# Graph attention in three layers: 64-row transposes, a new order of each phase, the mask added on VectorE, one bank normalised on GpSimd

## The chip, the cores and the metric

The kernel runs on one core of one Trainium2 chip. The metric is the device time of one execution in microseconds (us), as the median of several runs. The core has five engines with a queue each: TensorE (PE; its weight loads are shown apart as PEld), VectorE (DVE), ScalarE (ACT), GpSimd (POOL) and SyncE (SP), which issues the transfers here. They run side by side and wait for one another by semaphores only.

## The reference

128 graphs of 128 nodes with 256 features pass through three layers of masked attention and one layer of another kind, each with a residual and a layer norm. The change touches the three attention layers alone:

```python
q = split_heads(x @ Wq); k = split_heads(x @ Wk); v = split_heads(x @ Wv)   # 4 heads of 64
sim = jnp.einsum('bhid,bhjd->bhij', q, k) * scale
sim = jnp.where(adjacency_mask[:, None, :, :], sim, neg)
attn = jax.nn.softmax(sim, axis=-1)
out = jnp.einsum('bhij,bhjd->bhid', attn, v)
...
x = _layernorm(x + (out @ Wo + bo), axis=-1)
```

## The kernel before

**Tiling.** Two graphs (GB = 2) make one item, a square of 128 rows by 512 columns in every stage. Two streams of items run interleaved (s = 0, 1; each with four PSUM banks of its own, SC0, SC1, WK0 and WK1). A layer has 32 iterations of two items, so the three layers have 96 iterations and 192 items; then the fourth layer (`graph`, lines 602 to 714 on TensorE) follows, in 32 iterations.

**Phases.** Every engine has a function `attention` with the order of its work written out by hand. It runs two phases, one for each stream. In a phase of stream s the items are: `now` of stream s (its second half is done: weighted values, output projection, residual), `nxt` of stream s (its first half: transposed x, q, k and v), and `ending` of the other stream (its scores and softmax). An item thus begins in one phase of its stream, has its softmax in the phase of the other stream, and ends in the next phase of its own.

**TensorE in a phase** (lines 558 to 575): `transpose_x` (four 128x128 transposes of x into SC1), `scores` of the other stream (two bf16 matmuls of identity by `mask_add` put the mask into SC0 and SC1, line 518; then eight matmuls of 64 rows, recorded as 16, are added to it, line 525, in pairs that take the upper and the lower 64 rows), `weighted_values` (line 547), `project_qk` (24 matmuls, line 464, q into WK1, k into WK0), `project_out` (12 matmuls into SC1), `project_v` (12 into SC0), and at the end `transpose_probs` of the other stream (eight 128x128 transposes, line 535, four into WK0 and four into WK1).

**VectorE in a phase** (lines 979 to 1000): `pt0` (WK0 to SBUF), `split_lo` (low part of x transposed), `maxima` of the two banks from PSUM (line 939), `statistics` (line 971), `normalise` bank 0 (reciprocal and product, line 948), `ot_lo` (line 958), `normalise` bank 1, `k_out` (line 934), `residual` (line 966).

**ScalarE in a phase** (lines 789 to 808): `pt1` (WK1 to SBUF), `split_hi`, `exps` of bank 0 (four exponentials from PSUM, each with its row sum; line 765), `ot_hi`, `exps` of bank 1, `q_out`, `rstd_of`, `v_out`.

**GpSimd in a phase** (lines 389 to 397): `mask_term` (mask words to a bf16 term, line 361), `norm_rows` (line 385), `add_bias` (line 368). The SP queue loads x and the mask and stores the result; its code is not touched.

**Which waits matter here.** `project_qk` waits for both parts of x transposed, `weighted_values` for `pt0` and `pt1`, `project_out` for `ot_hi` and `ot_lo`, `scores` for q, k and v of its item, its mask term, and for the residual of the item before in the same stream. All waits are on counts of semaphores that grow by one for each item.

## Time and profile before

| | |
|---|---|
| median of 3 runs | 2928.45 us (2922.9 to 2930.23) |
| profiled execution | 2928.63 us |
| its span, first to last instruction | 2926.8 us (1.83 us less) |
| granted TensorE clock, mean over the span | 0.992 |
| busy share of the span: PE, DVE, ACT, POOL | 97%, 73%, 66%, 28% |

The profile is of one execution. A busy TensorE means that at least one matmul is under way; matmuls overlap, so their mean duration is longer than the distance between their starts. A time beside a line counts what the engine needed for instructions of that line; "idle before" is time in which the engine had nothing to run ahead of them, with the instruction that ended it.

### The profile page before, as it was taken

The numbers are of one execution on the slowest core, as the hardware profiler recorded it, in microseconds if no ns is written. First come the engines' busy times: TensorE is split into PE (matmuls) and PEld (weight loads), VectorE is DVE, ScalarE is ACT, GpSimd is POOL, SyncE is SP. The second block draws the span as 40 slices with busy tenths as digits, with TensorE's granted clock in tenths as the row PEclk, the third lists the DMA queues.
The fourth block names the chain that finished last, engine by engine and source line by source line (L and its number), as shares of the span: only waits on it lengthen the run. The fifth ranks groups of instructions, "written<-read, shape, count | busy, mean of one in ns | idle before, by whom it ended". The sixth has DMA issues, their size and how long they took to land.

```text
span 2926.8 us, 87166 instructions
## 1 busy us (share of the span) xinstructions
PE 2840.7 (97%) x29612; PEld 2560.9 (87%) x29612; DVE 2132.8 (73%) x6042; ACT 1930.4 (66%) x7425; POOL 809.3 (28%) x1357
## 2 busy tenths in 40 slices
PE   8999999999999999999999999979999999999997
PEld 7999999989999999989999999968888888888886
DVE  5777777777777777777777777747777777777776
ACT  4556556556556556555655655638888888888886
POOL 2322322322332332332232232211222222222222
PEclk9999999999999999999999999989999999999998
DMA  2111111112111111122111111111111111111111
GB/s 75 55 59 53 55 59 53 56 59 70 53 58 56 53 58 56 53 60 75 53 57 57 53 57 57 53 46 53 55 54 55 56 56 56 56 56 56 55 54 37
DMA packets 231533, 164.67 MB, mean 56 GB/s; under 512 B 79312, under 2 KB 231504, under 8 KB 231504
## 3 DMA queue, kind: packets, MB, share of 16 engines
q1 hardware_dynamic: 231504, 164.31, 18.7%
q8 instruction: 15, 0.25, 0.0%
q14 instruction: 14, 0.11, 0.0%
HBM read 97.14 MB, written 67.11 MB: 56 GB/s over the span
## 4 chain that ended last, share of the span: by engine, by line
PE 94%; DVE 2%; ACT 2%; issue 1%; DMA 0%; ACTq 0%; POOL 0%; POOLq 0%; DVEq 0%; SPq 0%
PE psum L464 53%; PE psum L525 7%; PE psum L547 7%; PE psum L535 6%; PE psum L651 5%; PE psum L659 4%; PE psum L472 3%; PE psum L518 3%; PE psum L643 2%; PE psum L623 2%; DVE xt_lo L927 2%; ACT xt_hi L747 1%; PE psum L682 1%; ACT probs_all L854 0%; PE psum L586 0%
## 5 line engine op out<-in xcount | busy, mean ns | idle before, releaser
L765 ACT ACTIVATE probs_all<-psum,neg_max 128x128 f32<-128x128 f32 x1536 | 546.5, 381 | 328.6 <-DVE neg_max L939 328.6
L464 PE MATMUL psum<-xt_hi,w_hi 128*128 128x256 f32 x2304 | 500.5, 299 | 41.6 <-DVE xt_lo L927 41.6
L385 POOL TENSOR_SCALAR x_new<-y_sum,neg_mean,rstd 128x256 f32<-128x256 f32 x512 | 311.5, 616 | 590.5 <-ACT rstd L787 590.5
L464 PE MATMUL psum<-xt_hi,w_lo 128*128 128x256 f32 x2304 | 462.4, 282 | 0.0
L464 PE MATMUL psum<-xt_lo,w_hi 128*128 128x256 f32 x2304 | 462.2, 282 | 0.0
L464 PEld LDWEIGHTS psum<-xt_hi,w_hi 128*128 128x128 f32 x2304 | 351.9, 189 | 97.7 <-ACT xt_hi L747 53.2
L854 ACT ACTIVATE probs_all<-psum,neg_max 128x128 f32<-128x128 f32 x1024 | 365.8, 390 | 21.6 <-DVE neg_max L1060 21.6
L759 ACT ACTIVATE v_rows<-psum 128x512 f32<-128x512 f32 x192 | 114.8, 598 | 389.8 <-PE psum L464 389.8
L464 PEld LDWEIGHTS psum<-xt_lo,w_hi 128*128 128x128 f32 x2304 | 355.9, 189 | 0.0
L464 PEld LDWEIGHTS psum<-xt_hi,w_lo 128*128 128x128 f32 x2304 | 355.1, 189 | 0.0
L765 ACT ACTIVATION_READ_ACCUMULATOR probs_all<-psum,neg_max 128x1 f32 x1536 | 339.0, 221 | 0.0
L927 DVE TENSOR_TENSOR xt_lo<-psum,xt_hi 128x512 fp32r<-128x512 f32 x256 | 177.0, 692 | 214.2 <-ACT xt_hi L747 214.0
L953 DVE COPY probs_t_all<-psum 128x512 f32<-128x512 f32 x192 | 132.6, 691 | 217.4 <-PE psum L535 217.4
L948 DVE TENSOR_TENSOR probs_all<-probs_all,rcp 128x512 f32<-128x512 f32 x384 | 268.0, 698 | 13.2
L939 DVE TENSOR_REDUCE neg_max<-psum 128x4 f32<-128x512 f32 x384 | 247.3, 686 | 40.4 <-PE psum L525 40.4
L378 POOL TENSOR_SCALAR neg_mean<-mean_var 128x2 f32<-128x2 f32 x256 | 49.1, 192 | 815.9 <-DVE mean_var L976 815.9
L1070 DVE SCALAR_TENSOR_TENSOR probs_all<-psum,probs_all 128x128 f32<-128x128 f32 x1024 | 247.8, 287 | 22.8 <-ACT probs_all L854 13.4
L525 PEld LDWEIGHTS psum<-kt,qt 64*128 64x128 f32 x3072 | 186.3, 187 | 81.4 <-issue 81.4
L368 POOL TENSOR_TENSOR x_keep<-stage,bias_rows 128x512 f32<-128x512 f32 x192 | 246.3, 1283 | 40.7 <-DVE y_sum L966 16.5
L420 POOL TENSOR_TENSOR y_sum<-probs_all,x_keep 128x512 f32<-128x512 f32 x64 | 81.5, 1273 | 619.2 <-DVE probs_all L1099 619.2
L854 ACT ACTIVATION_READ_ACCUMULATOR probs_all<-psum,neg_max 128x1 f32 x1024 | 236.1, 231 | 0.0
L971 DVE BATCH_NORM_STATS2 bn<-y_sum 128x6 f32<-128x256 f32 x512 | 190.7, 414 | 51.5 <-POOL y_sum L420 51.4
(99 smaller groups left out, 6584.8 us busy)
## 6 DMA issues: line engine op xcount, KB each, us to landing
x_mid<-x_new SPq DMA_DIRECT2D x192, 256.0 KB, 2.1
stage<-x_mid SPq DMA_DIRECT2D x192, 256.0 KB, 2.6
stage<-in_x SPq DMA_DIRECT2D x64, 256.0 KB, 2.6
x_keep<-x_mid SPq DMA_DIRECT2D x64, 256.0 KB, 2.7
out<-x_new SPq DMA_DIRECT2D x64, 256.0 KB, 2.1
mask_words<-in_adj SPq DMA_DIRECT2D x256, 32.0 KB, 2.2
raw_w<-in_attn_w SPq DMA_DIRECT2D x3, 1024.0 KB, 5.7
raw_w<-in_gcn_w SPq DMA_DIRECT2D x1, 1024.0 KB, 5.8
```

Source lines behind the costliest of these rows:

```text
L368: pool.tensor_tensor(x_keep[s][:].rearrange("p (b f) -> p b f", b=GB), stage[s][:], bias_rows[:].unsqueeze(1).to_broadcast([P, GB, D]), AL ...
L385: last = pool.tensor_scalar(x_new[s][:, b * D:(b + 1) * D], y_sum[s][:, b * D:(b + 1) * D], neg_mean[s][:, b:b + 1], rstd[s][:, b:b + 1], ...
L464: last = pe.matmul(dst, left[a](c), right[b](c), start=(k == 0), stop=(k == n - 1))
L525: last = pe.matmul(psum[s][:, SC0 + r, o:o + N], qt[s][rows, c, b * N:(b + 1) * N], kt[s][rows, c, b * N:(b + 1) * N], start=False, stop=T ...
L547: last = pe.matmul(psum[s][r * DH:(r + 1) * DH, SC0, o:o + N], v_rows[s][:, v:v + DH], probs_t[s][:, r, c * GB + b, :], start=True, stop=True)
L765: last = act.activation(probs[s][:, b, h, :], psum[s][:, SC0 + b, h * N:(h + 1) * N], ACT.Exp, bias=neg_max[s][:, b * H + h:b * H + h + 1] ...
L854: last = act.activation(probs[s][:, p, i, :], psum[s][:, 2 * p + q, b * N:(b + 1) * N], ACT.Exp, bias=neg_max[s][:, p * 4 + i:p * 4 + i + ...
L927: dve.tensor_tensor(xt[s][LO][:].rearrange("p c n -> p (c n)"), psum[s][:, bank, :], xt[s][HI][:].rearrange("p c n -> p (c n)").bitcast(F3 ...
L939: dve.tensor_reduce(neg_max[s][:, b * H:(b + 1) * H], psum[s][:, SC0 + b, :].rearrange("p (h j) -> p h j", h=H), AX_X, ALU.max, negate=Tru ...
L948: dve.tensor_tensor(probs[s][:, b], probs[s][:, b], r.unsqueeze(2).to_broadcast([P, H, N]), ALU.mult) \
L971: last = dve.bn_stats(bn[s][:, b, :], y_sum[s][:, b * D:(b + 1) * D])
L1070: last = dve.scalar_tensor_tensor(probs[s][:, p, i, :], psum[s][:, 2 * p + q, o:o + N], THRESHOLD, probs[s][:, p, i, :], ALU.is_gt, ALU.mu ...
```

## The change

- **64-row transposes.** In the attention layers each 128x128 transpose becomes two of 64 rows (`transpose_half`): rows 0 to 63 go to one bank, rows 64 to 127 to the next, each against a 64x64 part of the identity. `transpose_x` makes 8 instead of 4 (into SC0 and SC1), `transpose_probs` 16 instead of 8 (into WK0 and WK1). The copies out of PSUM read and write halves of 64 columns in turn (`halves`), in as many instructions as before.
- **Mask.** The two mask matmuls go. VectorE adds `mask_add` to each bank of scores on its way from PSUM to `probs` in SBUF, and takes the maxima from there. The exponentials read and write `probs` in SBUF.
- **Division of work.** GpSimd multiplies bank 0 of the probabilities by the reciprocals; VectorE still does bank 1. ScalarE copies k out instead of VectorE.
- **Orders.** TensorE does `transpose_probs` of `now` behind `transpose_x`, ahead of `scores`, not at the end of the phase before. ScalarE, VectorE and GpSimd have new orders, and `q_out` and `v_out` run a phase later than they did. k is in SC0 and v in WK0 now. Two new semaphores, `x_seen` and `probs_seen`, are counted up by TensorE and waited for by nobody.

The diff, with lines of context, the credits of semaphores at the start, and blank lines left out:

```diff
@@ -151,6 +151,10 @@
+        HP = P // 2
...
+        def halves(flat_ap):
+            return flat_ap.rearrange("p (g a i) -> p a g i", a=2, i=HP)
@@ -182,8 +186,10 @@
+        masked_ready = [sems(f"masked{b}_ready") for b in range(GB)]
...
+        x_seen, probs_seen = sems("x_seen"), sems("probs_seen")
@@ -356,10 +362,15 @@
-                pool.wait_ge(scores_psum[s], freed)
+                pool.wait_ge(max_ready[1][s], freed)
...
+            def normalise(it, s):
+                pool.wait_ge(rcp_ready[0][s], it + FULL)
+                pool.tensor_tensor(probs[s][:, 0], probs[s][:, 0], rcp[s][:, 0:H].unsqueeze(2).to_broadcast([P, H, N]),
+                                   ALU.mult).then_inc(probs_ready[0][s], 1)
@@ -387,8 +398,9 @@
-                for s, other, summed in ((0, 1, before), (1, 0, now)):
+                for s, other, ending, summed in ((0, 1, now, before), (1, 0, nxt, now)):
+                    if ending is not None:
+                        normalise(ending, other)
@@ -429,7 +441,7 @@
-                pool.wait_ge(scores_psum[s], ATTN_ITS + FREED)
+                pool.wait_ge(max_ready[1][s], ATTN_ITS + FREED)
@@ -490,50 +502,59 @@
+            def transpose_half(s, bank, o, rows, a):
...
+                half = slice(a * HP, (a + 1) * HP)
+                return pe.transpose(psum[s][:, bank + a, o * HP:(o + 1) * HP], rows[half], ident[half, half])
...
-                transpose_rows(s, SC1, stage[s]).then_inc(xt_psum[s], 1)
+                for r in range(RG):
+                    pe.wait_ge(masked_ready[r][s], it + FREED)
+                pe.sem_inc(x_seen[s], 1)
+                for b in range(GB):
+                    for c in range(DC):
+                        for a in range(2):
+                            last = transpose_half(s, SC0, c * GB + b, stage[s][:, b, c * P:(c + 1) * P], a)
+                last.then_inc(xt_psum[s], 1)
...
-                project_t(s, WK0, WK).then_inc(k_psum[s], 1)
+                project_t(s, SC0, WK).then_inc(k_psum[s], 1)
...
-                project_rows(s, SC0, xt[s], WV).then_inc(v_psum[s], 1)
+                project_rows(s, WK0, xt[s], WV).then_inc(v_psum[s], 1)
...
-                pe.wait_ge(mask_ready[s], it + FULL)
...
-                pe.wait_ge(v_ready[s], it + FULL)
...
-                for r in range(RG):
-                    pe.matmul(psum[s][:, SC0 + r, :].rearrange("p (c b j) -> p c b j", c=DC, b=GB), ident_bf[:],
-                              mask_add[s][:].unsqueeze(1).to_broadcast([P, DC, GB, N]), start=True, stop=True)
...
-                                             kt[s][rows, c, b * N:(b + 1) * N],
-                                             start=False, stop=True, skip_group_check=True)
+                                             kt[s][rows, c, b * N:(b + 1) * N], start=True, stop=True)
...
-                for b in range(GB):
-                    pe.wait_ge(probs_ready[b][s], it + FULL)
+                pe.wait_ge(v_ready[s], it + FULL)
+                for r in range(RG):
+                    pe.wait_ge(probs_ready[r][s], it + FULL)
+                    pe.sem_inc(probs_seen[s], 1)
...
-                        last = pe.transpose(psum[s][:, WK0 + b, h * N:(h + 1) * N], probs[s][:, b, h, :], ident[:])
-                    last.then_inc(pt_psum[b][s], 1)
+                        last = [transpose_half(s, WK0, r * H + h, probs[s][:, r, h, :], a) for a in range(2)]
+                for a in range(2):
+                    last[a].then_inc(pt_psum[a][s], 1)
@@ -544,7 +565,7 @@
-                            last = pe.matmul(psum[s][r * DH:(r + 1) * DH, SC0, o:o + N], v_rows[s][:, v:v + DH],
+                            last = pe.matmul(psum[s][r * DH:(r + 1) * DH, WK0, o:o + N], v_rows[s][:, v:v + DH],
@@ -556,11 +577,11 @@
+                    if now is not None:
+                        transpose_probs(now, s)
@@ -571,8 +592,6 @@
-                    if ending is not None:
-                        transpose_probs(ending, other)
@@ -747,35 +766,47 @@
+            def split_halves_hi(it, s):
+                act.wait_ge(xt_psum[s], it + FULL)
+                act.wait_ge(v_psum[s], it + FREED)
+                act.activation(halves(xt[s][HI][:].rearrange("p c n -> p (c n)")),
+                               psum[s][:, SC0:SC0 + 2, 0:GB * P].rearrange("p a (g i) -> p a g i", i=HP), ACT.Copy) \
+                   .then_inc(xt_hi_ready[s], 1)
...
+            def k_out(it, s):
+                act.wait_ge(k_psum[s], it + FULL)
+                act.wait_ge(scores_psum[s], it + FREED)
+                act.activation(flat["k"][s], psum[s][:, SC0, :], ACT.Copy).then_inc(k_ready[s], 1)
...
-                act.activation(v_rows[s][:], psum[s][:, SC0, :], ACT.Copy).then_inc(v_ready[s], 1)
+                act.activation(v_rows[s][:], psum[s][:, WK0, :], ACT.Copy).then_inc(v_ready[s], 1)
...
-                act.wait_ge(pt_psum[b][s], it + FREED)
...
-                    last = act.activation(probs[s][:, b, h, :], psum[s][:, SC0 + b, h * N:(h + 1) * N], ACT.Exp,
+                    last = act.activation(probs[s][:, b, h, :], probs[s][:, b, h, :], ACT.Exp,
...
-                act.activation(probs_t[s][:, 1].rearrange("p h i -> p (h i)"), psum[s][:, WK1, :], ACT.Copy) \
+                act.activation(halves(probs_t_all[:, s, 0])[:, 1], psum[s][:, WK1, :].rearrange("p (g i) -> p g i", i=HP),
+                               ACT.Copy) \
...
-                act.activation(ot[s][HI][:].rearrange("p c n -> p (c n)"), psum[s][:, SC0, :], ACT.Copy) \
+                act.activation(ot[s][HI][:].rearrange("p c n -> p (c n)"), psum[s][:, WK0, :], ACT.Copy) \
@@ -787,25 +818,22 @@
+                    if ending is not None:
+                        q_out(ending, other)
+                    if nxt is not None:
+                        split_halves_hi(nxt, s)
...
-                    if nxt is not None:
-                        split_hi(nxt, s, SC1)
+                        ot_hi(now, s)
...
-                    if now is not None:
-                        ot_hi(now, s)
-                    if ending is not None:
...
-                    if nxt is not None:
-                        q_out(nxt, s)
+                        v_out(ending, other)
+                    if nxt is not None:
+                        k_out(nxt, s)
...
-                    if nxt is not None:
-                        v_out(nxt, s)
@@ -928,34 +956,43 @@
-            def k_out(it, s):
-                dve.wait_ge(k_psum[s], it + FULL)
-                dve.wait_ge(scores_psum[s], it + FREED)
-                dve.tensor_copy(flat["k"][s], psum[s][:, WK0, :]).then_inc(k_ready[s], 1)
+            def split_halves_lo(it, s):
+                dve.wait_ge(xt_hi_ready[s], it + FULL)
+                dve.tensor_tensor(halves(xt[s][LO][:].rearrange("p c n -> p (c n)")),
+                                  psum[s][:, SC0:SC0 + 2, 0:GB * P].rearrange("p a (g i) -> p a g i", i=HP),
+                                  halves(xt[s][HI][:].rearrange("p c n -> p (c n)")).bitcast(F32), ALU.subtract) \
+                   .then_inc(xt_lo_ready[s], 1)
...
+                dve.wait_ge(mask_ready[s], it + FULL)
+                dve.wait_ge(pt_psum[1][s], it + FREED)
+                dve.tensor_tensor(probs_all[:, s, b * GF:(b + 1) * GF].rearrange("p (c f) -> p c f", c=DC),
+                                  psum[s][:, SC0 + b, :].rearrange("p (c f) -> p c f", c=DC),
+                                  mask_add[s][:].rearrange("p b j -> p (b j)").unsqueeze(1).to_broadcast([P, DC, GB * N]),
+                                  ALU.add).then_inc(masked_ready[b][s], 1)
+                dve.wait_ge(masked_ready[b][s], it + FULL)
...
-                dve.tensor_reduce(neg_max[s][:, b * H:(b + 1) * H],
-                                  psum[s][:, SC0 + b, :].rearrange("p (h j) -> p h j", h=H),
+                dve.tensor_reduce(neg_max[s][:, b * H:(b + 1) * H], probs[s][:, b],
...
-                dve.wait_ge(rcp_ready[b][s], it + FULL)
-                dve.tensor_tensor(probs[s][:, b], probs[s][:, b], r.unsqueeze(2).to_broadcast([P, H, N]), ALU.mult) \
-                   .then_inc(probs_ready[b][s], 1)
+                if b == 1:
+                    dve.wait_ge(rcp_ready[b][s], it + FULL)
+                    dve.tensor_tensor(probs[s][:, b], probs[s][:, b], r.unsqueeze(2).to_broadcast([P, H, N]), ALU.mult) \
+                       .then_inc(probs_ready[b][s], 1)
...
-                dve.tensor_copy(probs_t[s][:, 0].rearrange("p h i -> p (h i)"), psum[s][:, WK0, :]) \
+                dve.tensor_copy(halves(probs_t_all[:, s, 0])[:, 0], psum[s][:, WK0, :].rearrange("p (g i) -> p g i", i=HP)) \
...
-                dve.tensor_tensor(ot[s][LO][:].rearrange("p c n -> p (c n)"), psum[s][:, SC0, :],
+                dve.tensor_tensor(ot[s][LO][:].rearrange("p c n -> p (c n)"), psum[s][:, WK0, :],
@@ -977,25 +1014,22 @@
-                        split_lo(nxt, s, SC1)
+                        split_halves_lo(nxt, s)
...
+                    if now is not None:
+                        ot_lo(now, s)
+                    if ending is not None:
+                        normalise(ending, other, 0)
...
-                        normalise(ending, other, 0)
-                    if now is not None:
-                        ot_lo(now, s)
-                    if ending is not None:
...
-                    if nxt is not None:
-                        k_out(nxt, s)
```

## Rows read from the trace of the kernel before

**Rows 1.** Page: busy time of each engine; chain that ended last, by engine.

```profile
PE 2840.7 (97%) x29612; PEld 2560.9 (87%) x29612; DVE 2132.8 (73%) x6042; ACT 1930.4 (66%) x7425; POOL 809.3 (28%) x1357
...
PE 94%; DVE 2%; ACT 2%; issue 1%; DMA 0%; ACTq 0%; POOL 0%; POOLq 0%; DVEq 0%; SPq 0%
```

**Rows 2.** Chain by time, 1000 to 1050 us: start, length, what.

```profile
1014.85 0.87 PE psum L535 x8
...
1024.76 0.87 PE psum L535 x8
...
1034.81 0.87 PE psum L535 x8
```

**Rows 3.** Busy time of each engine, 1000 to 1100 us.

```profile
1000.00:1100.00 100.00, 99.71 (x945) 91.07 (x944) 72.03 (x153) 59.69 (x232) 29.71 (x51) 1.00 0.18 56
```

**Rows 4.** Timeline of TensorE, one turn of phases: start, length, engine, line.

```profile
1004.64 1.03 PE L535 MATMUL psum<-ident,probs_all 128*128 128x128 f32 x8
1005.52 0.60 PE L472 MATMUL psum<-ident,stage 128*128 128x128 f32 x4
1005.95 0.59 PE L518 MATMUL psum<-mask_add,ident_bf 128*128 128x512 bf16 x2
1006.48 1.16 PE L525 MATMUL psum<-kt,qt 64*128 64x128 f32 x16
1007.57 1.09 PE L547 MATMUL psum<-probs_t_all,v_rows 128*64 128x128 f32 x16
1008.59 0.50 PE L464 MATMUL psum<-xt_hi,w_hi 128*128 128x256 f32 x2
```

**Rows 5.** Timeline of TensorE in the fourth layer.

```profile
2407.06 0.73 PE L651 MATMUL psum<-kt,qt 32*128 32x128 f32 x16
2407.61 0.62 PE L651 MATMUL psum<-m_rows 32*128 32x128 f32 x16
2408.16 0.50 PE L464 MATMUL psum<-xt_hi,w_hi 128*128 128x256 f32 x2
```

**Rows 6.** Weight loads by line, whole span: count, busy, mean ns, idle before.

```profile
L525 PEld LDWEIGHTS psum<-kt,qt 64*128 64x128 f32 x3072 | 186.3, 187 | 81.4 <-issue 81.4
L535 PEld LDWEIGHTS psum<-ident,probs_all 128*128 128x128 f32 x1536 | 173.0, 141 | 0.0
L547 PEld LDWEIGHTS psum<-probs_t_all,v_rows 128*64 128x64 f32 x3072 | 164.5, 137 | 27.0 <-DVE probs_t_all L953 4.1
...
L672 PEld LDWEIGHTS psum<-probs_t_all,v_rows 128*32 128x32 f32 x2048 | 52.4, 110 | 11.5 <-issue 11.1 <-DVE probs_t_all L1077 0.2
```

**Rows 7.** Groups by line, whole span: DVE, ACT and POOL.

```profile
L948 DVE TENSOR_TENSOR probs_all<-probs_all,rcp 128x512 f32<-128x512 f32 x384 | 268.0, 698 | 13.2
...
L927 DVE TENSOR_TENSOR xt_lo<-psum,xt_hi 128x512 fp32r<-128x512 f32 x256 | 177.0, 692 | 214.2 <-ACT xt_hi L747 214.0
...
L747 ACT ACTIVATE xt_hi<-psum 128x512 fp32r<-128x512 f32 x256 | 151.7, 593 | 23.6 <-PE psum L472 23.6
L821 ACT ACTIVATE square<-m_rows 128x512 f32<-128x512 f32 x64 | 40.5, 633 | 2.0
...
L368 POOL TENSOR_TENSOR x_keep<-stage,bias_rows 128x512 f32<-128x512 f32 x192 | 246.3, 1283 | 40.7 <-DVE y_sum L966 16.5 <-issue 8.1
```

**Rows 8.** Timeline of all engines, the same turn of phases.

```profile
1005.28 0.69 DVE L953 COPY probs_t_all<-psum 128x512 f32<-128x512 f32 x1 [1.17 <-PE psum L535]
...
1007.77 1.29 DVE L939 TENSOR_REDUCE neg_max<-psum 128x4 f32<-128x512 f32 x2 [0.25 <-PE psum L525]
...
1010.44 0.39 ACT L765 ACTIVATE probs_all<-psum,neg_max 128x128 f32<-128x128 f32 x1
...
1010.93 0.68 DVE L958 TENSOR_TENSOR ot_lo<-psum,ot_hi 128x512 fp32r<-128x512 f32 x1
...
1011.74 0.30 PEld L464 LDWEIGHTS psum<-w_hi,ot_hi 128*128 128x128 f32 x2 [0.24 <-issue]
...
1011.81 0.64 ACT L753 ACTIVATE qt<-psum 128x512 f32<-128x512 f32 x1
```

More of the change, by code:

```diff
@@ L339, in _ @@
         def _(pool):
-            credit(pool, mask_ready, x_keep_ready, keep_ready, neg_mean_ready, x_done)
+            credit(pool, mask_ready, probs_ready[0], x_keep_ready, keep_ready, neg_mean_ready, x_done)
             pool.memset(ident[:], 0.0).then_inc(const_ready, 1)
@@ L741, in _ @@
             credit(act, xt_hi_ready, v_ready, *exp_ready, pt_ready[1], ot_hi_ready, log_ready, rstd_ready,
-                   m_ready, sq_ready, ss_log_ready, inv_norm_ready, out_t_ready, q_ready, gt_ready[1])
+                   m_ready, sq_ready, ss_log_ready, inv_norm_ready, out_t_ready, q_ready, k_ready, gt_ready[1])
             def split_hi(it, s, bank):
@@ L921, in _ @@
         def _(dve):
-            credit(dve, xt_lo_ready, *max_ready, *rcp_ready, *probs_ready, pt_ready[0], ot_lo_ready, y_ready, bn_ready,
-                   mv_ready, n_ready, k_ready, *gate_ready, gt_ready[0], scale_step, scaled_ready)
+            credit(dve, xt_lo_ready, *masked_ready, *max_ready, *rcp_ready, probs_ready[1], pt_ready[0], ot_lo_ready, y_ready, bn_ready,
+                   mv_ready, n_ready, *gate_ready, gt_ready[0], scale_step, scaled_ready)
             def split_lo(it, s, bank):
```

## The prediction, made before the changed kernel was run

> **What bounds the kernel now.** I read the page first, for the engine that bounds it. TensorE is busy 97% of the span and makes up 94% of the chain that ended last; VectorE stands at 73% and ScalarE at 66% [rows 1]. Idle time of the others thus costs nothing so far. Then the chain in order of time, for the length of a phase: the transposes of the probabilities begin at 1014.85, 1024.76 and 1034.81 us, so the two phases of an iteration take 9.91 and 10.05 us, 9.98 on average [rows 2]. There are 192 phases, 1916 us of the 2928.63 of the profiled execution. What the change does to that execution is 192 times what it does to 9.98 us; the fourth layer keeps its instructions. The profiled execution and the median of the runs, 2928.45, differ by 0.01%, so the sum stands for both. From the windows I took each engine's work in a phase (a tenth of the stretch is 10.02 phases): VectorE 7.19 us, ScalarE 5.96, GpSimd 2.97 [rows 3]. The timeline gave the parts of a phase on TensorE as distances between starts, since busy lengths overlap [rows 4], and the other engines' dates around the waits [rows 8].
>
> **What leaves TensorE.** By starts [rows 4]: the eight transposes of probabilities take 1005.52 - 1004.64 = 0.88 us, the four of x 0.43, the mask matmuls 0.53 (with the wait ahead of the scores, below). Scores take 1.09 and weighted values 1.02. The remaining 9.98 - 3.95 = 6.03 us are 48 matmuls of projections, 3.02 for the 24 of q and k. Projections, scores and weighted values stay as they are. So 0.88 + 0.43 + 0.53 = 1.84 us go out of each phase.
>
> **What comes in.** 24 half transposes, each with 64 rows of weights, 128 columns of weights and 64 moving columns. No row shows one, so I bound the distance p between two.
> - From below: a whole transpose takes 0.88 / 8 = 0.110 us. Half the moving columns, with two halves side by side in the array, make a quarter: p = 0.0275 us.
> - From above, if they pair: as the scores, which have 64 rows too, but twice the moving columns: 1.09 / 16 = 0.068 us.
> - The 32-row matmuls of the fourth layer run four side by side and make 32 starts in 2408.16 - 2407.06 = 1.10 us, 0.034 each [rows 5]. Their weights have 128 columns as well, and they show that TensorE starts one load and one matmul this often. Four groups of rows side by side over 128 moving columns need as much array time per start as two over 64. This is the nearest row by far, and it holds a change of tile shape too; I take p = 0.031, midway between 0.0275 and 0.034. The 24 cost 0.74 us.
>
> Where the shape of the tiles changes there is a bubble: the weight loads of the scores stand idle for 81.4 us over 192 phases, 0.42 each, behind the mask matmuls, where all other loads run ahead [rows 6]. 16 starts at the pace of two side by side (0.110 / 2) are 0.88 us; the scores take 1.09 and the weighted values 1.02, so a run of small tiles costs 0.14 to 0.21 on top. Before, the shape changes ahead of scores, of weighted values and of q. After, it changes ahead of `transpose_x` (behind `project_v`), of weighted values and of q: the same number, but the one ahead of the scores went out with the mask's 0.53. So 0.15 comes back (0.10 to 0.21).
>
> Sum for a phase: 1.84 - 0.74 - 0.15 = 0.95 us less, 9.03 us. Over 192 phases 182 us: 2928.63 - 182 = 2747 us. With p and the bubble at the ends that I hold likely (24 x 0.0275 + 0.10 and 24 x 0.034 + 0.21) it is 2721 and 2773 us. With p = 0.068 and 0.21 exactly 1.84 comes in, and nothing is gained.
>
> **The two counts without a waiter.** `x_seen` and `probs_seen` put three semaphore instructions in a phase, and the trace before has none in a steady phase. The first stands at a change of shape, where TensorE drains anyway. If each of the other two drained it, they would cost up to the bubble, 2 x 0.15 x 192 = 58 us. TensorE's sequencer runs ahead of the array elsewhere (weight loads have no idle time between transposes [rows 6]), so I take nothing and keep 58 for the range.
>
> **VectorE.** Two additions of the mask from PSUM come in (0.69 each, as `xt_lo`, which also reads one PSUM and one SBUF operand [rows 7]); a product (0.70) and k's copy (0.69, as `pt0` [rows 8]) go out. 7.19 + 1.38 - 1.39 = 7.18 of 9.03 us: it doesn't become the bound by its sum. But the order matters. `project_out` waits for `ot_lo`, and ahead of `ot_lo` now stand `pt0`, `xt_lo`, mask, maximum, mask, maximum. Take the end of the probability transposes as zero. `pt0` starts about 0.20 later (four transposes end at 1004.64 + 0.44, it starts at 1005.28 [rows 4, 8]). Two independent instructions are 0.65 us apart (two maxima in 1.29 [rows 8]); one that waits for the one ahead of it adds the 0.69 and about 0.03 (13.2 us idle over 384 products [rows 7]). So 0.20 + 4 x 0.65 + 2 x 0.72 + 0.68 = 4.92, and the load of the projection's weights follows 0.13 behind `ot_lo` (1010.93 + 0.68 to 1011.74 [rows 8]): 5.05. TensorE comes there after 1.09 + 1.02 + 3.02 = 5.13. The slack is 0.08 us. Before there is a wait at the same place, 0.24 idle of the loads [rows 8], in one phase of two, which is what makes 10.05 out of 9.91. So I take no new wait and no gain here; the first rival prices one.
>
> A rule bears on this slack. The maxima now read SBUF. A product that reads SBUF alone takes 698 ns, a subtraction that reads PSUM 692 [rows 7], so I give them no gain. The Trainium skill (VectorE: DVE Perf Modes, The TRN2 errata) has a smaller fixed cost for VectorE from SBUF than from PSUM, 58 cycles against 120; an estimate by that page is 0.13 us less for the two maxima, and a slack of 0.21. The trace does not agree, and the sum goes by the rows.
>
> **ScalarE.** It gains k's copy (0.59, as `xt_hi`) and eight exponentials that read SBUF: a square from SBUF takes 633 ns where a copy from PSUM takes 593 [rows 7], so 8 x 0.04 = 0.32. 5.96 + 0.59 + 0.32 = 6.87 of 9.03 us; it loses some 0.9 us waiting for the weighted values between `pt1` and `ot_hi`, and keeps about 1.2. The exponentials start behind the first maximum, at 0.20 + 0.65 + 0.65 + 0.72 + 0.69 = 2.9; two fours of 1.37 (1010.44 to 1011.81 [rows 8]) and 0.16 end at 6.0, `v_out` and `k_out` at 7.2. `q_out` must end before the next scores, at 9.0, with two small activations and its own 0.64 [rows 8] ahead. That holds with over 1 us.
>
> **GpSimd.** It gains a product of 128x512, 1.28 us as `add_bias` [rows 7]: 2.97 + 1.28 = 4.25 us. It can start once the reciprocals of bank 0 are there, behind `ot_lo` at about 5.1, and ends at 6.4. The transposes that wait for it start at 9.03 - 0.74 x 2/3 = 8.5. Queued behind it are the mask term of the next phase's maxima, the norm and `add_bias`, which frees the buffer of x for SP's next load; each has the better part of a phase until it is used, a whole stream's turn for the load. VectorE's product for bank 1 follows the exponentials and the statistics, and ends at about 7.1. So the wait that `transpose_probs` brings to the head of a phase is covered by 1.4 us; uncovered, each 0.1 us costs 19 us.
>
> **The rivals.**
> 1. *`project_out` waits for `ot_lo`.* The slack is 0.08 us, and seven instructions stand in the chain; if each is 0.05 us slower (more GpSimd traffic in SBUF, copies in halves), 0.35 - 0.08 = 0.27 us a phase, 52 us: 2799. The same size comes from the two counts at full price, 2805. For it: the wait exists today. Against it: nothing in the rows makes these instructions slower. 2790 to 2870.
> 2. *The halves pair, but no faster than the scores*: p = 0.068, no change, 2929. Against it: the 32-row pace of 0.034.
> 3. *The halves don't pair, and the kernel is slower.* Each costs what a whole one does, 0.110, because its weights still have 128 columns and the two loads follow each other: 24 x 0.110 + 0.15 - 1.84 = 0.95 us more, +182 us, 3111. It decides from p = (1.84 - 0.15) / 24 = 0.070 on. For it: the mean load grows with its columns, 110, 137 and 187 ns at 32, 64 and 128, and 187 is a load of 64 rows [rows 6]. Against it: 32-row loads of 128 columns do overlap [rows 5], and loads of transposes are shorter, 141. The Trainium skill (TensorE: Matmul & The Clock Gate, LDWEIGHTS) has that the columns set a load's time and not the rows, with which the trace agrees so far (187 ns against 110); with loads in series it gives this rival.
> 4. *More than forecast*: p at its lower bound, no bubble, and today's wait at `project_out` gone (0.07 on average): 1.84 - 0.66 + 0.07 = 1.25 us, 240 us, 2689.
>
> **How the numbers follow.** Forecast, 2747 us with a range of its own of 2708 to 2790: 58%. Rival 1: 20%. Rival 2: 5%, of which 3 lie within 0.3%. Rival 3: 8%. Rival 4: 9%. About 0.3% is what a measurement of this kernel can tell from no change. Faster thus has 58 + 20 + 2 + 9 = 89%, same 3, slower 8. The range leaves out rivals 2 and 3, the tip of rival 1 and most of rival 4: 2700 to 2860.
>
> **What would show it.** Right: a phase of about 9.0 us in the chain; 24 half transposes in 0.7 to 0.8 us between starts; scores directly behind them without the 0.42 us of idle loads; the chain still nearly all TensorE. Wrong: starts of halves 0.05 us apart or more (rivals 2, 3); loads of `project_out` idle behind `ot_lo` in both phases (rival 1); TensorE waiting at the head of a phase for a product, v or q.

## The result and the profile after

The changed kernel takes 2693.16 us (median of 4 runs, 2689.82 to 2697.66) against 2925.68 (2920.68 to 2930.23): a ratio of 0.9207, 95% interval 0.9183 to 0.923. It is 232 us faster, where 182 was forecast, and 7 us below the range of 2700 to 2860. The profiled execution took 2697.66 us, 231 less than that of before.

The page of the changed kernel: busy time of each engine, and the chain that ended last by engine. They answer to [rows 1].

```profile
PE 2614.0 (97%) x31532; PEld 2417.6 (90%) x31532; DVE 2078.4 (77%) x6042; ACT 2097.1 (78%) x7617; POOL 1069.6 (40%) x1549
...
PE 93%; DVE 3%; ACT 2%; issue 1%; DMA 0%; SPq 0%; POOL 0%; ACTq 0%; POOLq 0%; DVEq 0%
```

TensorE is still the bound; the others have moved closer to it. The chain in order of time (start, length, what) answers to [rows 2]:

```profile
1000.11 0.89 PE psum L508 x24
1001.00 0.95 PE psum L544 x16
1001.94 1.02 PE psum L568 x16
1002.97 5.89 PE psum L476 x48
1008.86 0.89 PE psum L508 x24
...
1017.60 0.89 PE psum L508 x24
```

There are four entries in a phase and none of another engine. A phase takes (1017.60 - 1000.11) / 2 = 8.745 us, both alike, where there were 9.91 and 10.05. 192 x (9.98 - 8.745) = 237 us.

The timeline of the same stretch answers to [rows 4] and [rows 8]; the lines of the projections between the first and the last shown are left out.

```profile
1000.04 0.46 PE L508 MATMUL psum<-ident,stage 64*128 64x64 f32 x8
...
1000.34 0.66 PE L508 MATMUL psum<-ident,probs_all 64*128 64x64 f32 x16
...
1000.77 0.98 PEld L544 LDWEIGHTS psum<-kt,qt 64*128 64x128 f32 x16
1000.83 1.11 PE L544 MATMUL psum<-kt,qt 64*128 64x128 f32 x16
...
1001.03 0.69 DVE L990 COPY probs_t_all<-psum 128x512 f32<-128x512 f32 x1 [1.37 <-PE psum L508]
...
1001.87 1.09 PE L568 MATMUL psum<-probs_t_all,v_rows 128*64 128x128 f32 x16
...
1002.90 0.50 PE L476 MATMUL psum<-xt_hi,w_hi 128*128 128x256 f32 x2
...
1004.87 0.68 DVE L995 TENSOR_TENSOR ot_lo<-psum,ot_hi 128x512 fp32r<-128x512 f32 x1
...
1005.73 0.31 PEld L476 LDWEIGHTS psum<-w_hi,ot_hi 128*128 128x128 f32 x2
1005.84 0.40 PE L476 MATMUL psum<-w_hi,ot_hi 128*128 128x256 f32 x2
...
1008.46 0.40 PE L476 MATMUL psum<-w_hi,xt_lo 128*128 128x256 f32 x2
...
1008.79 0.46 PE L508 MATMUL psum<-ident,stage 64*128 64x64 f32 x8
```

By starts: the 24 halves take 1000.83 - 1000.04 = 0.79 us, the 16 of the probabilities among them 1000.83 - 1000.34 = 0.49, 0.031 each; the scores take 1.04 (1.09 before; their loads start 0.06 ahead of the first matmul and have no idle time), the weighted values 1.03, the projections 1002.90 to 1008.79, 5.89 us with a bubble of about 0.10 at their end (two matmuls come about every 0.24, and the transposes start 0.33 after the last pair). Before, the projections took 6.03 without a bubble at their end. The loads of `project_out` follow the others in their pace, with no idle time shown; `ot_lo` ends at 1005.55, 0.18 ahead of them.

Busy time of each engine over 100 us (11.44 phases) answers to [rows 3]: VectorE 6.87 us a phase, ScalarE 6.71, GpSimd 4.33.

```profile
1000.00:1100.00 100.00, 100.00 (x1208) 94.97 (x1208) 78.60 (x170) 76.79 (x268) 49.54 (x69) 1.00 0.21 64
```

The groups whose work is new, from the page (count, busy us, mean ns, idle before them), answer to [rows 7]:

```profile
L795 ACT ACTIVATE probs_all<-probs_all,neg_max 128x128 f32<-128x128 f32 x1536 | 596.1, 390 | 13.1 <-DVE neg_max L976 2.1
...
L372 POOL TENSOR_TENSOR probs_all<-probs_all,rcp 128x512 f32<-128x512 f32 x192 | 200.0, 1042 | 704.8 <-DVE rcp L982 704.8
...
L976 DVE TENSOR_REDUCE neg_max<-probs_all 128x4 f32<-128x512 f32 x384 | 263.7, 687 | 13.3
...
L970 DVE TENSOR_TENSOR probs_all<-psum,mask_add 128x512 f32<-128x512 f32 x384 | 261.5, 681 | 0.3 <-PE psum L544 0.3
```

A maximum from SBUF takes 687 ns, as long as from PSUM before (1.29 for two [rows 8]). The addition of the mask takes 681. GpSimd's product takes 1042, less than the 1283 of `add_bias` from which it was priced.

### The profile page after: what moved, and what is told of

The parts are those of the page before. It is cut to its first block, busy times and chain, and to the rows that moved or that the text cites. A ratio compares the mean times of both kernels' runs of the same rounds, so it can differ in the third digit from the quotient of the medians.

```text
span 2695.9 us, 92155 instructions
## 1 busy us (share of the span) xinstructions
PE 2614.0 (97%) x31532; PEld 2417.6 (90%) x31532; DVE 2078.4 (77%) x6042; ACT 2097.1 (78%) x7617; POOL 1069.6 (40%) x1549
## 4 chain that ended last, share of the span: by engine, by line
PE 93%; DVE 3%; ACT 2%; issue 1%; DMA 0%; SPq 0%; POOL 0%; ACTq 0%; POOLq 0%; DVEq 0%
PE psum L476 56%; PE psum L568 7%; PE psum L544 7%; PE psum L508 6%; PE psum L670 5%; PE psum L678 5%; PE psum L662 2%; PE psum L642 2%; DVE xt_lo L955 2%; ACT xt_hi L766 1%; PE psum L701 1%; PE psum L484 1%; ACT probs_all L882 0%; PE psum L605 0%; DMA raw_w<-in_attn_w 0%
## 5 line engine op out<-in xcount | busy, mean ns | idle before, releaser
L795 ACT ACTIVATE probs_all<-probs_all,neg_max 128x128 f32<-128x128 f32 x1536 | 596.1, 390 | 13.1 <-DVE neg_max L976 2.1
L372 POOL TENSOR_TENSOR probs_all<-probs_all,rcp 128x512 f32<-128x512 f32 x192 | 200.0, 1042 | 704.8 <-DVE rcp L982 704.8
L882 ACT ACTIVATE probs_all<-psum,neg_max 128x128 f32<-128x128 f32 x1024 | 366.5, 391 | 21.3 <-DVE neg_max L1094 21.3
L809 ACT ACTIVATE ot_hi<-psum 128x512 fp32r<-128x512 f32 x192 | 114.9, 599 | 266.5 <-PE psum L568 266.5
L795 ACT ACTIVATION_READ_ACCUMULATOR probs_all<-probs_all,neg_max 128x1 f32 x1536 | 287.9, 187 | 0.0
L976 DVE TENSOR_REDUCE neg_max<-probs_all 128x4 f32<-128x512 f32 x384 | 263.7, 687 | 13.3
L970 DVE TENSOR_TENSOR probs_all<-psum,mask_add 128x512 f32<-128x512 f32 x384 | 261.5, 681 | 0.3 <-PE psum L544 0.3
L379 POOL TENSOR_TENSOR x_keep<-stage,bias_rows 128x512 f32<-128x512 f32 x192 | 248.2, 1293 | 1.5 <-DVE y_sum L1003 1.3
L882 ACT ACTIVATION_READ_ACCUMULATOR probs_all<-psum,neg_max 128x1 f32 x1024 | 236.0, 230 | 0.0
L1094 DVE TENSOR_REDUCE neg_max<-psum 128x4 f32<-128x512 f32 x256 | 170.0, 685 | 65.4 <-PE psum L670 65.4
L568 PE MATMUL psum<-probs_t_all,v_rows 128*64 128x128 f32 x3072 | 212.8, 281 | 4.6 <-DVE probs_t_all L990 4.6
```

The costliest lines, as they stand in the source:

```text
L372: pool.tensor_tensor(probs[s][:, 0], probs[s][:, 0], rcp[s][:, 0:H].unsqueeze(2).to_broadcast([P, H, N]), ALU.mult).then_inc(probs_ready[0 ...
L379: pool.tensor_tensor(x_keep[s][:].rearrange("p (b f) -> p b f", b=GB), stage[s][:], bias_rows[:].unsqueeze(1).to_broadcast([P, GB, D]), AL ...
L568: last = pe.matmul(psum[s][r * DH:(r + 1) * DH, WK0, o:o + N], v_rows[s][:, v:v + DH], probs_t[s][:, r, c * GB + b, :], start=True, stop=True)
L795: last = act.activation(probs[s][:, b, h, :], probs[s][:, b, h, :], ACT.Exp, bias=neg_max[s][:, b * H + h:b * H + h + 1], accum_out=row_su ...
L882: last = act.activation(probs[s][:, p, i, :], psum[s][:, 2 * p + q, b * N:(b + 1) * N], ACT.Exp, bias=neg_max[s][:, p * 4 + i:p * 4 + i + ...
L970: dve.tensor_tensor(probs_all[:, s, b * GF:(b + 1) * GF].rearrange("p (c f) -> p c f", c=DC), psum[s][:, SC0 + b, :].rearrange("p (c f) -> ...
```

## The experiments

**Theory A**: the gain is work that left TensorE (the mask, and transposes in halves side by side), and a wait of `project_out` for `ot_lo` that stood in both phases before and is gone. **Rivals**: B, the date of `ot_lo` has no part in it and the new order on TensorE has; C, a half is short by itself, and pairs don't matter; D, GpSimd's share is what keeps VectorE in time; E, the semaphore counts on TensorE drain it.

### The wait alone, in the kernel before

```diff
+                    if now is not None:
+                        ot_lo(now, s)
                     if ending is not None:
                         normalise(ending, other, 0)
-                    if now is not None:
-                        ot_lo(now, s)
-                    if ending is not None:
                         normalise(ending, other, 1)
```

> The kernel before with one move: on VectorE ot_lo stands ahead of both normalise calls. Theory A: part of the gain of the whole change is the wait of project_out for ot_lo, which stood in both phases before and cost 0.235 us a phase (projections 6.03 us between starts before, 5.89 - 0.10 for the new bubble after). ot_hi ends at 1010.57, so ot_lo can end at 1011.25 and not at 1011.61, and the wait goes: 192 x 0.235 = 45 us less, 2875 to 2890 us. Rival B: the projections got shorter through the new order and tile shapes on TensorE, not through VectorE's date: within 5 us of before.

Measured: 2880.24 us against 2926.32, ratio 0.9846 (0.983 to 0.9863), 46 us less. The chain by time of this kernel:

```profile
1006.37 5.90 PE psum L464 x48
1012.27 0.87 PE psum L535 x8
...
1022.02 0.87 PE psum L535 x8
```

A phase takes 9.75 us. By starts the projections take 5.81 (1006.30 to 1012.11 in its timeline) where they took 6.03; the 5.90 of the chain runs from the end of the weighted values to the end of the last pair. So the wait cost 9.98 - 9.75 = 0.23 us a phase. It can be seen in the phase that looked free of it in the trace before, too, in the timeline of the kernel before:

```profile
1021.35 0.40 PE L464 MATMUL psum<-xt_hi,w_lo 128*128 128x256 f32 x2
1021.67 0.48 PE L464 MATMUL psum<-w_hi,ot_hi 128*128 128x256 f32 x2
1021.99 0.40 PE L464 MATMUL psum<-w_lo,ot_hi 128*128 128x256 f32 x2
```

Pairs of projections start about every 0.24 us. Here two steps are 0.32: the first pair of `project_out` comes late, and its loads start 0.40 after the loads ahead of them (1021.24 to 1021.64), not 0.24. No idle time stands beside it, because the pair ahead still counts as under way when the late one starts. That is 0.16 us in this phase; in the other the steps are 0.46 and 0.31 (1011.31, 1011.77, 1012.08), 0.29 us. The phases of 9.91 and 10.05 us are longer than 9.75 by as much. B falls.

### The halves undone

```diff
-                for b in range(GB):
-                    for c in range(DC):
-                        for a in range(2):
-                            last = transpose_half(s, SC0, c * GB + b, stage[s][:, b, c * P:(c + 1) * P], a)
-                last.then_inc(xt_psum[s], 1)
+                transpose_rows(s, SC1, stage[s]).then_inc(xt_psum[s], 1)
...
-                        last = [transpose_half(s, WK0, r * H + h, probs[s][:, r, h, :], a) for a in range(2)]
-                for a in range(2):
-                    last[a].then_inc(pt_psum[a][s], 1)
+                        last = pe.transpose(psum[s][:, WK0 + r, h * N:(h + 1) * N], probs[s][:, r, h, :], ident[:])
+                    last.then_inc(pt_psum[r][s], 1)
```

The four copies out of PSUM are those of before again.

> The changed kernel with whole 128x128 transposes in the same places (x into SC1, probabilities into WK0 and WK1), all else kept. Theory A: 12 whole transposes take 12 x 0.110 = 1.31 us where the 24 halves take 0.79 us between starts, and the bubble ahead of transpose_x moves to the scores: 0.52 us a phase, +100 us on the changed kernel (2780 to 2800). Rival B: the halves are worth less, and the order and the mask made most of the gain: under +50 us.

Measured: 2797.15 us, ratio 0.9563 (0.9547 to 0.9579), 104 us more than the changed kernel. Its chain by time:

```profile
1004.92 0.44 PE psum L484 x4
1005.35 0.87 PE psum L551 x8
1006.23 1.09 PE psum L540 x16
...
1014.24 0.44 PE psum L484 x4
```

A phase takes 9.32 us. The transposes are back at 1.31 and the scores at 1.09. This kernel stands next to the one with the wait alone: what it adds to that one is the mask on VectorE, with the new orders, the new division of work and the counts, and it takes 2880.24 - 2797.15 = 83 us off, 0.43 a phase. So the gain has three parts: 46 for the wait, 83 for the mask with what came along with it, 104 for the halves. That the 0.43 are the mask's, the run without the mask shows below.

### The wait put back

```diff
-                    if now is not None:
-                        ot_lo(now, s)
                     if ending is not None:
                         normalise(ending, other, 0)
+                    if now is not None:
+                        ot_lo(now, s)
```

> The changed kernel with one move: on VectorE the reciprocal of bank 0 stands ahead of ot_lo, so that ot_lo waits for the exponentials of bank 0. Theory A: ot_lo then ends at about 1006.2 and not at 1005.55, project_out's loads start at 1006.3 and not at 1005.73: 0.5 to 0.65 us a phase, +95 to +125 us on the changed kernel. Rival B (project_out does not hang on ot_lo's date, there is room elsewhere): under +20 us.

Measured: 2786.6 us, ratio 0.9523 (0.9507 to 0.9539), 93 us more than the changed kernel. One reciprocal of 0.18 us ahead of `ot_lo` does it, because it waits for the exponentials. From the timeline of VectorE and TensorE:

```profile
1004.20 0.18 DVE L982 RECIPROCAL rcp<-row_sum 128x4 f32<-128x4 f32 x1 [0.40 <-ACT probs_all L795]
...
1005.10 0.48 PE L476 MATMUL psum<-w_hi,ot_hi 128*128 128x256 f32 x2 [0.26 <-DVE ot_lo L995]
...
1008.12 0.46 PE L508 MATMUL psum<-ident,stage 64*128 64x64 f32 x8
```

Now the wait has a name in the row. The size is just under what was expected (95 to 125), the mechanism is A's.

### Halves in another order, and halves that cannot pair

The first run issues four upper halves and then four lower ones:

```diff
-                for b in range(GB):
-                    for c in range(DC):
-                        for a in range(2):
+                for a in range(2):
+                    for b in range(GB):
+                        for c in range(DC):
```

and the same within each bank of the probabilities.

> The changed kernel with the halves issued in another order: first all upper halves of a group (four), then all lower ones, so that two neighbours mostly use the same 64 rows. Same instructions, same tiles. Theory A: the pace of 0.033 us comes from two halves side by side; neighbours in the same rows follow each other at half a whole transpose or more, 0.055 to 0.066: 24 x 0.022 to 0.033 = 0.5 to 0.8 us a phase, +100 to +150 us. Rival C: a half is just a short instruction and its pace is that of issuing; the order changes nothing, within 10 us of the changed kernel.

Measured: 2705.89 us, ratio 0.9243 (0.9228 to 0.9258), 13 us more than the changed kernel, not 100. The medians are hardly apart beyond the noise, but a phase of its chain takes 8.80 us and not 8.745, some 10 us over 192 phases. Taken alone that speaks for C. The second run has all halves on the same 64 rows (the lower half of x and of the probabilities is left out, the upper one transposed twice):

```diff
-                half = slice(a * HP, (a + 1) * HP)
+                half = slice(0, HP)
```

> The changed kernel with all 24 half transposes of a phase on rows 0 to 63 (the upper half is transposed twice and the lower one is left out of the computation). No two of them can stand side by side, in whatever order TensorE takes them. Theory A (pairs): two starts 0.060 apart and together become single starts 0.055 to 0.060 apart, 24 x 0.025 to 0.030 = 0.6 to 0.7 us a phase, +115 to +140 us on the changed kernel. Rival C (a half is short by itself): within 15 us of the changed kernel, as the other order was.

Measured: 2831.84 us, ratio 0.9676 (0.966 to 0.9692), 139 us more than the changed kernel, at the upper end of A's figure. C falls. The timeline of TensorE with the upper rows only:

```profile
1004.19 0.70 PE L508 MATMUL psum<-ident,stage 64*128 64x64 f32 x8
1004.74 1.09 PE L508 MATMUL psum<-ident,probs_all 64*128 64x64 f32 x15
1005.61 0.37 PE L544 MATMUL psum<-kt,qt 64*128 64x128 f32 x1
1005.66 0.22 PE L508 MATMUL psum<-ident,probs_all 64*128 64x64 f32 x1
1005.73 1.11 PE L544 MATMUL psum<-kt,qt 64*128 64x128 f32 x15
```

By starts the 16 halves of the probabilities take 1005.73 - 1004.74 = 0.99 us, twice the 0.49 of the changed kernel.

The rows hold a second fact: a matmul of the scores starts at 1005.61, ahead of the last half transpose at 1005.66, which stands before it in TensorE's program. So by the starts that the profile records, TensorE does not start its matmuls strictly in the order of the program. The same can be seen in the two phases that follow (1015.09 ahead of 1015.15, 1024.59 ahead of 1024.64).

That would explain why the other order costs so little. In that kernel, a window of 0.05 us that opens 0.01 after the first half of x starts shows what has started by its end:

```profile
1005.40 0.28 PE L508 MATMUL psum<-ident,stage 64*128 64x64 f32 x2
```

The same view of the kernel with the upper rows only:

```profile
1004.19 0.27 PE L508 MATMUL psum<-ident,stage 64*128 64x64 f32 x1
```

With upper rows alone, one half starts in the first 0.06 us. In the other order two have started by then, although the first four issued are all upper halves. Two upper ones don't start that close in the second run, so TensorE must have taken a lower one ahead of its turn. For this kernel that is argued from the starts, as these rows don't name the half; that TensorE does change the order, the rows of the second run show.

### The mask alone, in the kernel before

The two mask matmuls are taken out of the kernel before and the scores start their own sums; the mask is left out of the computation.

```diff
-                for r in range(RG):
-                    pe.matmul(psum[s][:, SC0 + r, :].rearrange("p (c b j) -> p c b j", c=DC, b=GB), ident_bf[:],
-                              mask_add[s][:].unsqueeze(1).to_broadcast([P, DC, GB, N]), start=True, stop=True)
...
-                                             start=False, stop=True, skip_group_check=True)
+                                             start=True, stop=True)
```

> The kernel before without the two mask matmuls (the mask is left out of the computation; GpSimd still makes the term). Theory A: they cost 0.53 us between starts, 0.10 of it the bubble that the scores keep, so 0.43 a phase goes; VectorE is still busy with xt_lo when the scores are ready, by some 0.1 us, and project_out waits that much longer for ot_lo. 0.33 to 0.43 us a phase, 63 to 82 us less, 2845 to 2865 us. Rival: the mask matmuls cover a wait of the scores for q, k or v, and less than 30 us is gained.

Measured: 2868.72 us, ratio 0.9805 (0.979 to 0.982), 58 us less than before, some 5 us short of what was expected. From its timeline, the loads of `project_out` in two phases in turn, with the transposes of x and the scores between them, and the first pair of `project_out` of a third phase:

```profile
1002.09 0.30 PEld L464 LDWEIGHTS psum<-w_hi,ot_hi 128*128 128x128 f32 x2 [0.33 <-issue]
...
1005.91 0.60 PE L472 MATMUL psum<-ident,stage 128*128 128x128 f32 x4
...
1006.44 1.16 PE L522 MATMUL psum<-kt,qt 64*128 64x128 f32 x16
...
1011.73 0.30 PEld L464 LDWEIGHTS psum<-w_hi,ot_hi 128*128 128x128 f32 x2 [0.26 <-issue]
...
1021.46 0.48 PE L464 MATMUL psum<-w_hi,ot_hi 128*128 128x256 f32 x2 [0.16 <-DVE ot_lo L954]
```

From the transposes of x to the scores it is 1006.44 - 1005.91 = 0.53 us, where it was 1006.48 - 1005.52 = 0.96 with the mask: 0.43 us, 83 us over 192 phases, as the kernel with whole transposes gained. But the loads of `project_out` are idle in both phases now. The two steps at its first pair are 0.48 and 0.31 us in one phase (1011.28, 1011.76, 1012.07) and 0.55 and 0.31 in the next (1020.91, 1021.46, 1021.77), a wait of 0.34 us on average where it was 0.23. TensorE comes earlier and VectorE does not by as much, so of the 0.43 us some 0.12 are given back to the wait, and 58 us are left.

### GpSimd's share, and the counts

Bank 0 normalised on VectorE again, behind `ot_lo`; GpSimd's call goes:

```diff
-                if b == 1:
-                    dve.wait_ge(rcp_ready[b][s], it + FULL)
+                dve.wait_ge(rcp_ready[b][s], it + FULL)
```

> The changed kernel with bank 0 of the probabilities normalised on VectorE again, behind ot_lo, and not on GpSimd. Theory A: VectorE then works 7.6 of 8.75 us a phase, all of it behind ot_lo and ahead of the next pt0, which is 1.3 us later than the residual's end: nothing on the path moves, within 6 us of the changed kernel. Rival D: GpSimd's share is what makes VectorE early enough; the residual, the statistics or pt0 come late, +20 to +80 us.

Measured: 2697.22 us, ratio 0.9213 (0.9199 to 0.9227). No difference that the runs can tell. VectorE is busy 85.14 of 100 us and nothing is late. D falls.

Each count four times:

```diff
-                pe.sem_inc(x_seen[s], 1)
+                for _ in range(4):
+                    pe.sem_inc(x_seen[s], 1)
```

and `probs_seen` in the same way.

> The changed kernel with each count of x_seen and probs_seen made four times: 12 semaphore instructions on TensorE's queue in a phase and not 3. Theory A: the sequencer runs ahead of the array and the counts cost nothing, within 6 us of the changed kernel. Rival E: each count drains TensorE, then 9 more cost up to 0.15 us each, 1.35 us a phase, +260 us; at a fifth of that price +50 us.

Measured: 2714.62 us, ratio 0.9276 (0.9264 to 0.9289), 21 us more than the changed kernel, and 17 more than the 2697.47 that it took when it was run again. Neither A nor E is right. A phase of the chain takes 8.84 us (1012.42 to 1021.26) where it took 8.745, some 0.09 more for nine more counts. By starts, the three more of `x_seen` cost nothing, as the transposes of x take 0.30 with them and without. Six more of `probs_seen` make the 16 halves and the scores behind them longer, 1003.82 to 1005.44 and 1.62 us in place of 1.53: about 15 ns each. That is no drain, which was put at 0.15 us. It doesn't follow that the change's own counts cost as much: in the last run below one count fewer leaves a steady phase as long as it was.

### Two small moves, and the changed kernel again

237 us by phases against 231 measured: part of the difference is at the starts of the second and third layer. There VectorE splits the new weights, and `pt0` stands behind that. The timeline of the changed kernel there, and then its busy times from 569 to 575 us (the third figure from the end is the granted clock):

```profile
569.08 2.00 DVE L1042 TENSOR_TENSOR w_lo<-raw_w,w_hi 128x1536 fp32r<-128x1536 f32 x1
...
571.73 1.90 PE L568 MATMUL psum<-probs_t_all,v_rows 128*64 128x128 f32 x16 [1.92 <-DVE probs_t_all L990]
```

```profile
569.00:575.00 6.00, 4.08 (x38) 3.56 (x35) 5.90 (x9) 1.86 (x8) 3.20 (x2) 0.74 0.22 55
```

TensorE is idle for 1.92 us, the granted clock of the stretch is 0.74 (both levels, 1.2 and 2.4 GHz, in part), and the weighted values take 1.90 us and not 1.09. The phase takes 12.29 us (567.91 to 580.20 between starts of `transpose_x`), 3.5 more than a steady one; in the kernel before it took 11.68 (644.04 to 655.72 between starts of `transpose_probs`), 1.7 more.

```diff
+                    if split is not None and s == 0:
+                        split_qkv_hi(split)
                     if now is not None:
                         pt0(now, s)
                     if nxt is not None:
                         split_halves_lo(nxt, s)
+                    if split is not None and s == 0:
+                        split_qkv_lo(split)
...
                 for r in range(RG):
                     pe.wait_ge(probs_ready[r][s], it + FULL)
-                    pe.sem_inc(probs_seen[s], 1)
+                pe.sem_inc(probs_seen[s], 1)
+                for r in range(RG):
```

> The changed kernel with two small moves that the runs so far point to. First, at the two starts of a layer VectorE makes the high part of the new weights, then pt0 and xt_lo, and only then the low part (2.00 us), so that the weighted values no longer stand 1.9 us behind it; the phase there takes 12.29 us against 8.745 elsewhere. Second, one count of probs_seen for both banks, 2 counts in a phase and not 3. Theory A: q and k then wait about 1.6 us for the low part, 1.2 us less than now, and the clock falls less: 1.2 to 2 us at each of two places, and 192 x 0.012 = 2 us for the count, 4 to 6 us less than the changed kernel in all. Rival: the low part in the middle delays the maxima and project_out by as much, and nothing is gained.

> The changed kernel once more, on the same chip, as what the other run of this call is compared with: 2693 us.

Measured: 2691.1 us, ratio 0.9206 (0.9193 to 0.9219), beside 2697.47, ratio 0.9217 (0.9201 to 0.9233), for the changed kernel again. The medians differ by 6 us as A had it, but the intervals overlap, so a faster version isn't established. The second move shows nothing: three steady phases take 26.26 us (999.97 to 1026.23 in its chain), 8.75 each, with one count fewer. In the profile the first move does what it should: that phase takes 10.82 us (568.82 to 579.64), and the clock stays at 1.00, though TensorE is idle for nearly as long:

```profile
573.48 0.48 PE L476 MATMUL psum<-xt_hi,w_hi 128*128 128x256 f32 x2 [1.73 <-DVE w_lo L1066]
```

## Why the prediction was wrong

- **The step that failed** is the wait at `project_out`: "So I take no new wait and no gain here". The prediction saw the wait, sized it by the difference of the two phases, 10.05 against 9.91, at 0.07 us on average, and left it in the 6.03 us of the projections, half of it in the 3.02 of q and k. Both phases held it. It cost 0.23 us a phase, 46 us alone in the kernel before. The sum kept all of it; without it the forecast would have been 2747 - 46 = 2701 us, 8 from what was measured.
- **Why it went.** In the changed kernel `ot_lo` no longer stands behind the statistics and the product of bank 0; in the kernel before, taking it out from behind the product alone was enough. Its chain was predicted to end 4.92 us after the probability transposes; it ends at 1005.55 - 1000.83 = 4.72, because independent instructions on VectorE start 0.60 apart (1004.27 to 1004.87 for the second maximum and `ot_lo`) and not 0.65. The prediction halved 1.29 us, the time of two maxima together [rows 8]; one takes 686 ns, so the row already had the second start 0.60 after the first.
- **Luck in the slack.** TensorE's loads arrive at 1005.73 - 1000.83 = 4.90 us, not at the predicted 5.13, in which part of the old wait was counted. Both ends of the slack came 0.20 to 0.23 us early, so it is thin as predicted, but by errors that cancel. With VectorE's chain as predicted, the loads would have come at 5.05 and waited 0.15 us a phase, 29 us by an estimate from these numbers: a part of rival 1. It did not come.
- **Mask and transposes** were right: 0.95 us a phase and 182 us predicted, 83 + 104 = 187 measured. The halves take 0.79 us and a bubble of 0.10, 0.89 in all, where 0.74 and 0.15 were put; p is 0.033 on average, with the slower first pair in it, and 0.031 among the probabilities, the value taken midway between the lower bound and [rows 5]. The scores lose their bubble (1.09 to 1.04), which was left in their 1.09. Rivals 2 and 3 fall; pairing, on which they turned, is what makes the pace.
- **VectorE's maxima** from SBUF are no faster than from PSUM: 687 ns against 686. By the fixed costs of the Trainium skill that were weighed there (VectorE: DVE Perf Modes, The TRN2 errata), an estimate is 65 ns less for each. The trace of after doesn't agree with it, as the rows of before didn't.
- **ScalarE and GpSimd** were right in kind: 6.71 us a phase against 6.87, 4.33 against 4.25 (VectorE 6.87 against 7.18), and no wait from either on TensorE in a steady phase.
- **The counts** were put at nothing, with 58 us at most. Nine more cost 17 to 21 us, less than a tenth of what drains were put at. What the change's own three cost is open; one fewer gained nothing in a steady phase.
- **Rival 4** (2689 us) is where the time came out, by other terms: it took the wait at its 0.07 and made up the rest with the lowest price of the halves and no bubble, and neither is what was measured. That its figure fits is luck.

## What to carry to other kernels

Where an engine that bounds the kernel waits on a date in every period, compare the starts of equal instructions on both sides of the wait with their usual distance. The difference of two periods shows only how unequal they are, and a row without idle time can still start late. Equal instructions that overlap start closer together than their joint time divided by their number. An edit that removes work from the bounding engine gains its full price only if the engine it waits for comes earlier by as much: the mask was worth 58 us with the wait in place, and 83 in the step that had no wait.

## What the runs showed of the hardware

- Two 64-row transposes of 64 columns run side by side: 16 take 0.49 us between starts, and 0.99 with all of them on the same rows. The order of issue hardly matters (13 us in all), although neighbours then share their rows.
- By the starts in the profile, TensorE does not start its matmuls strictly in the order of the program: with all halves on the upper rows, a matmul of the scores started at 1005.61, ahead of the half transpose before it at 1005.66.
- Six more semaphore counts in a stream of small transposes cost about 0.09 us, some 15 ns each; three more at a change of tile shape cost nothing that the starts show.
- After an idle time of 1.92 us the granted clock was 0.74 over a stretch of 6 us that holds it, the lower of its two levels for some 3 of them (an estimate from the mean of 0.74); in another run an idle time of 1.73 us, at another place of the phase, left it at 1.00.
- GpSimd multiplied 128x512 by a broadcast operand in 1042 ns, where an addition of one row of 256 to both graphs took 1283 before and 1293 after.
